# First attention's scores as three one-pass products in rounds over the four heads

### What does this kernel compute?

```python
# T = 512 tokens, C = 512, 16 heads of 32; per core one batch row
kv = (mem @ W_kv).reshape(B, Nkv, 2, HEADS, HEAD_DIM)
k = kv[:, :, 0].transpose(0, 2, 1, 3)
v = kv[:, :, 1].transpose(0, 2, 1, 3)
q = (x @ W_q).reshape(B, Nq, HEADS, HEAD_DIM).transpose(0, 2, 1, 3)
attn = softmax(jnp.einsum('bhqd,bhkd->bhqk', q, k) * SCALE)
out = jnp.einsum('bhqk,bhkd->bhqd', attn, v)
...
x = x + tanh(g_xattn[0]) * xattn(layernorm(x), ctx_1024, ...)
x = x + tanh(g_ffn[0]) * ffn(layernorm(x), ...)     # second attention, then the experts
```

### What was edited?

Queries and keys of the first attention get a main part and a rest in fp32r, and lie in the arena, which now spans the whole raw tile. ScalarE writes the main part of the keys (before, VectorE copied them) and of the queries; VectorE writes the rests, reading the banks. A step's scores are made in three rounds (main x main, rest x main, main x rest), and each round goes over the four heads; only the last round signals. Banks that were free after the main copy are now free after the rest. VectorE's order is: rest of queries 0, the four maxima of step 0, rests of queries 1 and 2, and the rest of queries 3 at the end of step 0. A semaphore of the layer norm is merged with another to make room.

```diff
--- before.py
+++ after.py
@@ -127,15 +127,15 @@
 
 
     with ExitStack() as early:
-        arena = apart(early, "arena", [P, 16384], F32R)
+        arena = apart(early, "arena", [P, E * WE], F32R)
     raw = sb("raw", [P, E * WE])
     plain = lambda at, shape: raw[:, at:at + shape[0] * shape[1]].rearrange("p (g t) -> p g t", g=shape[0])
-    qa, ka = plain(16384, (G, T)), plain(18432, (G, T))
     krb, rqb = raw[:, 16384:16384 + T], plain(18432, (G, T))
     qb, kb = plain(20480, (G, T)), plain(22528, (G, T))
     view = lambda at, shape: arena[:, at:at + shape[0] * shape[1] * shape[2]].rearrange(
         "p (a k c) -> p a k c", a=shape[0], k=shape[1])
     a_wq, a_wk, a_wv, a_wp = (view(n * 4096, (2, KC, C)) for n in range(4))
+    qa, ka = view(16384, (2, G, T)), view(20480, (2, G, T))
     b_wq = view(0, (2, KC, 2 * C))
     b_kva = view(8192, (2, KC, 2 * P))
     b_kvb = arena[:, 10240:10240 + 2 * C].rearrange("p (a c) -> p a c", a=2)
@@ -262,7 +262,7 @@
     tg_ready, res_ready = sem("tg_ready"), sem("res_ready")
     wk_main, wk_rest, wq_main, wq_rest = sem("wk_main"), sem("wk_rest"), sem("wq_main"), sem("wq_rest")
     wv_main, wv_rest, wp_main, wp_rest = sem("wv_main"), sem("wv_rest"), sem("wp_main"), sem("wp_rest")
-    a_stat, rstd_ready, xn_ready = sem("a_stat"), sem("rstd_ready"), sem("xn_ready")
+    a_stat, qk_rest, xn_ready = sem("a_stat"), sem("qk_rest"), sem("xn_ready")
     ctx_turned, ctx_main, ctx_rest = sem("ctx_turned"), sem("ctx_main"), sem("ctx_rest")
     x_turned, x_main, x_rest = sem("x_turned"), sem("x_main"), sem("x_rest")
 
@@ -406,7 +406,7 @@
             nc.gpsimd.tensor_tensor(a_wv[:, 1, part], v[:, part], a_wv[:, 0, part].bitcast(F32),
                                     ALU.subtract).then_inc(wv_rest, 1)
         pool.wait_ge(a_stat, TT + 2)
-        nc.gpsimd.tensor_tensor(rstd[:], veps[:], mhalf[:], ALU.pow).then_inc(rstd_ready, 1)
+        nc.gpsimd.tensor_tensor(rstd[:], veps[:], mhalf[:], ALU.pow).then_inc(const_ready, 1)
         for dst, src in ((bias, b_proj), (w1[:], w_ln1)):
             pool.dma_start(dst, src.partition_broadcast(P)).then_inc(wide_in, 16)
         for g in range(2, G):
@@ -417,7 +417,7 @@
         pool.wait_ge(wide_in, 2 * 16)
         pool.wait_ge(tg_ready, 1)
         nc.gpsimd.tensor_scalar(bias, bias, tgx[:, 1:2], 1.0, ALU.mult, ALU.mult).then_inc(const_ready, 1)
-        pool.wait_ge(const_ready, 5)
+        pool.wait_ge(const_ready, 6)
         pool.wait_ge(xn_ready, TT)
         for t in range(TT):
             nc.gpsimd.tensor_tensor(x_tok[:, t], x_tok[:, t], bias, ALU.add).then_inc(res_ready, 1)
@@ -592,7 +592,11 @@
     def _(act):
         def a_queries(g):
             act.wait_ge(a.q_sum, g + 1)
-            nc.scalar.activation(qa[:, g], bank[A_BANK["q"][g]], ACT.Copy, scale=HD ** -0.5).then_inc(a.q_main, 1)
+            nc.scalar.activation(qa[:, 0, g], bank[A_BANK["q"][g]], ACT.Copy, scale=HD ** -0.5).then_inc(a.q_main, 1)
+
+        def a_keys(g):
+            act.wait_ge(a.k_sum, g + 1)
+            nc.scalar.activation(ka[:, 0, g], bank[A_BANK["k"][g]], ACT.Copy).then_inc(a.k_main, 1)
 
         def b_queries(g):
             act.wait_ge(b.q_sum, g + 1)
@@ -622,9 +626,12 @@
             nc.scalar.activation(ctxT[:, 0, n, :], bank[CTX_TURN_BANK[n]], ACT.Copy).then_inc(ctx_main, 1)
         for g in range(G):
             wk_main_of(g)
+        a_keys(0)
         act.wait_ge(wv_in, 16)
         for n in range(2):
             nc.scalar.activation(a_wv[:, 0, 2 * n:2 * n + 2], v[:, 2 * n:2 * n + 2], ACT.Copy).then_inc(wv_main, 1)
+        for g in range(1, G):
+            a_keys(g)
         for n in range(KC):
             act.wait_ge(x_turned, n + 1)
             nc.scalar.activation(xT[:, 0, n, :], bank[X_TURN_BANK[n]], ACT.Copy).then_inc(x_main, 1)
@@ -835,8 +842,13 @@
             nc.vector.tensor_tensor(w[:, 1, g], src[:, g], w[:, 0, g].bitcast(F32), ALU.subtract).then_inc(rest, 1)
 
         def a_keys(g):
-            dve.wait_ge(a.k_sum, g + 1)
-            nc.vector.tensor_copy(ka[:, g], bank[A_BANK["k"][g]]).then_inc(a.k_main, 1)
+            dve.wait_ge(a.k_main, g + 1)
+            nc.vector.tensor_tensor(ka[:, 1, g], bank[A_BANK["k"][g]], ka[:, 0, g].bitcast(F32), ALU.subtract).then_inc(qk_rest, 1)
+
+        def a_queries(g):
+            dve.wait_ge(a.q_main, g + 1)
+            nc.vector.scalar_tensor_tensor(out=qa[:, 1, g], in0=bank[A_BANK["q"][g]], scalar=HD ** -0.5,
+                                           in1=qa[:, 0, g].bitcast(F32), op0=ALU.mult, op1=ALU.subtract).then_inc(qk_rest, 1)
 
         turned_rests(ctxT, CTX_TURN_BANK, ctx_main, ctx_rest)
         for g in range(G):
@@ -851,7 +863,7 @@
         last.then_inc(a_stat, 1)
         dve.wait_ge(a_stat, TT + 1)
         nc.vector.tensor_scalar(veps[:], mv[:, :, 1], EPS, None, ALU.add).then_inc(a_stat, 1)
-        dve.wait_ge(rstd_ready, 1)
+        dve.wait_ge(const_ready, 5)
         for t in range(TT):
             nc.vector.tensor_scalar(xn[:, t], x_tok[:, t], mv[:, t, 0:1], rstd[:, t:t + 1],
                                     ALU.subtract, ALU.mult).then_inc(xn_ready, 1)
@@ -920,8 +932,11 @@
         def a_row_rest(t):
             row_rest(a, t, xT[:, 1, :, cols(t)], xT[:, 0, :, cols(t)], a_bank("y", t))
 
+        a_queries(0)
         for h in range(HG):
             a_max(0, h)
+        a_queries(1)
+        a_queries(2)
         dve.wait_ge(res_ready, TT)
         for n in range(NSTEPS):
             i, g = divmod(n, G)
@@ -939,6 +954,8 @@
                 recips_copied(a, i - 1, a_bank("r", i - 1))
             if later:
                 a_max(n + 1, 3)
+            if n == 0:
+                a_queries(3)
             if i and g == 0:
                 tile_output(a, i - 1)
             if i and g == 1:
@@ -1284,7 +1301,7 @@
             return bank[at]
 
         def take_a(*key):
-            return take_place(a, A_PLACE, {4: (a.q_main, 1), 5: (a.q_main, 2), 6: (a.q_main, 3)}, key)
+            return take_place(a, A_PLACE, {4: (qk_rest, G + 1), 5: (qk_rest, G + 2), 6: (qk_rest, G + 3)}, key)
 
         def take_b(*key):
             return take_place(b, B_PLACE, {4: (b.q_main, 4), 6: (rope_read, 4)}, key)
@@ -1333,13 +1350,16 @@
         def a_scores(n):
             t, g = divmod(n, G)
             if n < G:
-                pe.wait_ge(a.q_main, n + 1)
-                pe.wait_ge(a.k_main, n + 1)
+                pe.wait_ge(qk_rest, G + n + 1)
             if n == 0:
                 pe.wait_ge(a.v_ready, TT)
-            for h in range(HG):
-                to = take_a("s", n, h)
-                pe.matmul(to, qa[head(h), g, cols(t)], ka[head(h), g, :], start=True, stop=True).then_inc(a.score_sum, 1)
+            for m, (a_, b_) in enumerate(TERMS):
+                for h in range(HG):
+                    to = take_a("s", n, h) if m == 0 else a_bank("s", n, h)
+                    last = pe.matmul(to, qa[head(h), a_, g, cols(t)], ka[head(h), b_, g, :], start=(m == 0), stop=(m == 2),
+                                     skip_group_check=True)
+                    if m == 2:
+                        last.then_inc(a.score_sum, 1)
 
         pe.wait_ge(ctx_rest, KC)
         for g in range(G):
@@ -1351,7 +1371,7 @@
             last.then_inc(x_turned, 1)
         pe.wait_ge(wv_rest, 2)
         for t in range(TT):
-            pe.wait_ge(a.k_main, t + 1)
+            pe.wait_ge(qk_rest, t + 1)
             a_values(t)
         pe.wait_ge(x_rest, KC)
         for g in range(G - 1):
@@ -1375,7 +1395,7 @@
             if i and g == 3:
                 turn_rows(a, i - 1, take_a("y", i - 1))
             if n == 1:
-                pe.wait_ge(a.q_main, G)
+                pe.wait_ge(qk_rest, 2 * G)
             if n:
                 weigh_tile(a, n - 1, TT)
         turn_recips(a, TT - 1, take_a("r", TT - 1), TT - 1)
```

### What did one profiled run look like?

One profiled execution on the slowest core, in us unless ns is written; L12 is line 12 of the kernel. 1 busy time (PEld: TensorE's weight loads), 2 busy tenths in 40 slices (PEclk: granted clock), 3 DMA queues, 4 the chain that ended last, 5 costly groups with the idle time before them and its releaser, 6 DMA issues.

```text
span 390.4 us, 7567 instructions; the slowest of 8 cores (383.3 to 390.4 us)
## 1 busy us (share of the span) xinstructions
PE 353.0 (90%) x2970; PEld 242.6 (62%) x2970; DVE 197.4 (51%) x465; ACT 175.5 (45%) x443; POOL 172.8 (44%) x138
## 2 busy tenths in 40 slices
PE   2799999999999999999999898998799699999980
PEld 2578776766676799766767666777544344444440
DVE  0573088979788634247775756537625135111110
ACT  2524489868685502446776656224012123223220
POOL 3066390164462313517962501105504366766753
PEclk9999999999999999999999998999989899999996
DMA  6992032000000001022971000970239656556534
GB/s 169 291 291 87 0 111 109 2 2 2 2 3 2 3 3 26 2 107 71 286 293 52 29 0 29 289 252 0 73 118 261 159 93 97 79 94 96 82 43 49
DMA packets 11186, 36.63 MB, mean 94 GB/s; under 512 B 1472, under 2 KB 6352, under 8 KB 9104
## 3 DMA queue, kind: packets, MB, share of 16 engines
q1 hardware_dynamic: 4800, 26.70, 21.1%
q0 software_dynamic: 5776, 8.41, 13.6%
q10 hardware_dynamic: 576, 1.05, 0.7%
HBM read 30.12 MB, written 6.03 MB: 93 GB/s over the span
## 4 chain that ended last, share of the span: by engine, by line
PE 63%; DMA 11%; ACT 10%; DVE 5%; POOL 4%; issue 4%; SPq 1%; POOLq 1%; DVEq 0%
PE banks L91 15%; PE banks L1612 9%; PE banks L1295 7%; PE banks L1323 6%; PE banks L1632 5%; ACT prob L654 5%; DMA x_tok<-in_x 4%; DMA probT<-rows_table,cs 4%; PE banks L1342 4%; ACT probT L649 3%; PE banks L1489 3%; PE banks L1307 3%; PE banks L1492 2%; PE banks L1315 2%; DMA out<-probT,cs 2%
## 5 line engine op out<-in xcount | busy, mean ns | idle before, releaser
L870 DVE TENSOR_REDUCE neg_max<-banks 128x1 f32<-128x512 f32 (+3 forms) x128 | 71.3, 580 | 39.9 <-PE banks L1342 22.0
L654 ACT ACTIVATE prob<-banks,neg_max 128x512 f32<-128x512 f32 (+3 forms) x128 | 77.4, 612 | 10.1 <-DVE neg_max L870 9.8
L555 POOL DMA_INDIRECT out<-probT,cs x30 | 46.9, 1563 | 34.7 <-DMA out<-probT,cs 22.4
L1612 PE MATMUL banks<-raw,probT 128*128 128x512 f32 (+1 forms) x120 | 56.2, 613 | 0.7 <-ACT probT L777 0.7
L1295 PE MATMUL banks<-ident,prob 128*128 128x128 f32 x416 | 55.7, 280 | 1.1 <-ACT prob L654 0.2
L1295 PEld LDWEIGHTS banks<-ident,prob 128*128 128x128 f32 x416 | 44.7, 141 | 17.2 <-ACT prob L654 7.7
L649 ACT ACTIVATE probT<-banks 128x512 f32<-128x512 f32 (+3 forms) x64 | 33.3, 521 | 37.3 <-PE banks L1295 37.2
L91 PE MATMUL banks<-xT,arena 128*128 128x256 f32 (+1 forms) x276 | 42.4, 309 | 0.0
L91 PEld LDWEIGHTS banks<-xT,arena 128*128 128x128 f32 x276 | 37.6, 190 | 4.6 <-issue 2.1
L875 DVE COPY probT<-banks 128x512 f32<-128x512 f32 (+3 forms) x64 | 37.0, 580 | 2.9 <-PE banks L1295 2.6
L1612 PEld LDWEIGHTS banks<-raw,probT 128*128 128x128 f32 x120 | 22.5, 197 | 23.9 <-issue 22.8
(11 more groups left out here) (205 smaller groups left out, 531.2 us busy)
## 6 DMA issues: line engine op xcount, KB each, us to landing
raw<-in_routed SPq DMA_DIRECT2D x8, 1536.0 KB, 14.2
stage<-in_Wq SPq DMA_DIRECT2D x2, 1024.0 KB, 6.1
stage<-in_ctx SPq DMA_DIRECT2D x1, 1024.0 KB, 6.1
prob<-in_W_k SPq DMA_DIRECT2D x2, 512.0 KB, 11.2
v<-in_W_v SPq DMA_DIRECT2D x1, 1024.0 KB, 15.6
x_tok<-in_x SPq DMA_DIRECT2D x1, 1024.0 KB, 17.3
stage<-in_W_q SPq DMA_DIRECT2D x2, 512.0 KB, 20.3
stage<-in_W_proj SPq DMA_DIRECT2D x1, 1024.0 KB, 18.4
```

Source lines behind the costliest of these rows:

```text
L555: nc.gpsimd.indirect_dma_start(out[n], bass.IndirectOffsetOnAxis(ap=scatter_at[:, k:k + 1], axis=0), o_rows[:, k % 2, SIDES[n]], None, com ...
L654: nc.scalar.activation(prob[:, n % 2, h, 0:width], at[:, 0:width], ACT.Exp, bias=neg_max[:, n % 2, h:h + 1], accum_out=exp_sum[:, t, head_ ...
L870: nc.vector.tensor_reduce(neg_max[:, n % 2, h:h + 1], at[:, 0:width], AX_X, ALU.max, negate=True).then_inc(s.max_done, 1)
L1612: last = pe.matmul(bank[2 + k % 2], x_cols[:, k % 2, c], block_weights(k, c * C), start=(c == 0), stop=(c == KC - 1))
```

### What were the times without the change?

| | us |
|---|---|
| median of 3 runs | 393.43 (390.88 to 395.53) |
| the profiled execution | 392.25 |
| its slowest core's span (core 5) | 390.4 |
| spans of the 8 cores | 383.3 to 390.4 |
| granted TensorE clock of the cores | 0.979 to 0.989 |
| TensorE matmuls busy | 353.0 (90%) |
| VectorE busy | 197.4 (51%) |
| ScalarE busy | 175.5 (45%) |
| GpSimd busy | 172.8 (44%) |

### What happened to the run time?

Change in run time: +0.83%.

The kernel after takes 397.75 us (median of 18 runs), the kernel before 394.12 us (median of 18 runs beside them). The ratio is 1.0083, 95% interval 1.0058 to 1.0109: slower by 3.3 us or 0.8%, where 0.3% faster was forecast. Both medians hold some slow executions of over 400 us (in the changed kernel's, groups of four cores show a lower granted clock), and all ratios here leave such executions out, which makes this one that of 396.83 to 393.49 us. The time lies within the range that was forecast, but it moved the other way.

What follows compares the result with a forecast made beforehand. From about 48 to 125 us a TensorE and ScalarE loop was taken to set each step, TensorE hardly idle. 3 us off and 2 us on, about 1 us gained: 392.3 us, range 388.0 to 399.0.

Steps and rivals of the forecast that it cites:

- The forecast's gain: a group of scores falls from 1.07 to 0.85 to 0.90 us: TensorE's score groups: eight records (1.07 to 1.14 us) become three one-pass bunches of four, lasting 0.85 to 0.90 us.
- the rival that twelve weight loads would not overlap: Score groups on TensorE take 1.6 us each; 0.5 us in 15 groups plus 2 us: 402 us; slower by over 1%: 0.23.
- The forecast's gain again: 0.2 us in each of some 15 groups, 3 us: First attention's TensorE and ScalarE loop: shorter score groups take about 0.2 us off some 15 groups, 3 us together.
- The forecast's cost: 2 us once, where rests 1 and 2 hold up the second scores: First step: second scores wait for VectorE's four maxima and two rests until near 52.7 us, not 50.66: about 2 us lost.
- The rests later in the first step are hidden or cost tenths.: VectorE's rests later in the first step, after those of queries 1 and 2: hidden, or costing tenths of a us.
- The keys' move from VectorE to ScalarE lies under the value projections.: Ahead of the first attention: moving the keys to ScalarE is hidden under the value projections; no size given.

### Why the forecast of a small gain was wrong

**The main cause.** The change was slower because VectorE's rests of the queries stand in its instruction order where the first steps' chain runs: the second scores waited for two of them (1.5 us of idle TensorE), the fourth for a third. With only those rests added to the kernel before, and its old products kept, it took 398.56 us (ratio to the kernel before 1.0116, 1.0078 to 1.0155). With the whole change but the rests of queries 1 and 2 ahead of the first four maxima, and that of queries 3 two maxima later, it took 395.04 us (1.0007, 0.9974 to 1.0040), against 1.0083 (1.0058 to 1.0109) of the change itself. In the first attention, on the median of the cores, the rests cost 3.1 us (120.11 to 123.22 us with them alone) and the shorter groups gave back 1.85 us (to 121.37 us with the whole change). The forecast had 2 and 3 us for these two, so both terms of its sum were off, and together they turned its sign.

**The forecast's gain: a group of scores falls from 1.07 to 0.85 to 0.90 us.** Right. It fell to 0.90 us, and the rival that twelve weight loads would not overlap (1.6 us a group) is out: the twelve loads cover 0.53 us together. (That rival's own terms, 0.5 us in 15 groups and 2 us, give 402.9 us, not 402.) TensorE: Matmul & The Clock Gate of the Trainium skill gives in its section on LDWEIGHTS a load time of columns / 1.2 in ns, 107 ns for 128 columns; twelve in a row would be 1.28 us, an estimate, and this trace shows them done in less than half of that, although it records 183 ns for each. The same page says in its section The mechanism, on packing small matmuls, that loads overlap running matmuls when their row groups differ, and with that the trace agrees: in it the loads overlap each other as well.

**The forecast's gain again: 0.2 us in each of some 15 groups, 3 us.** Mis-sized, and one of the two steps that turned the sum. A group was 0.17 us shorter, and only three of a tile's four groups lie on the chain: in the step whose chain goes through the reciprocals, the normalised output and its projection nothing is won. A tile of four steps went from 22.03 to 21.54 us, from one projection's start to the next, which is close to 3 x 0.17. Against the kernel with the rests alone, whose groups are the old ones, the first attention was 1.85 us shorter, not 3. Against the kernel before, 1.3 us of that shows from the fourth scores on (1.1 us up to the sixteenth, 0.2 us behind them).

**The forecast's cost: 2 us once, where rests 1 and 2 hold up the second scores.** The mechanism was right, and for these two rests the size as well: with the rests alone the third scores came 9.31 us behind the first instead of 7.23, 2.1 us later. In the change the second scores came 4.13 us behind the first for 2.69, and their group was itself drawn out (1.56 us, where such a group takes 0.97), as one of its banks was not free until the second rest had read it.

**"The rests later in the first step are hidden or cost tenths."** Too low, and the other one: the sum put them at nothing. The rest of queries 3 waits for ScalarE's main part, which stands behind the eight exponentials of two steps, and VectorE holds the third step's maxima behind it. Those began 2.2 us behind their scores, where they had begun 1.2 us behind them; ScalarE idled 0.75 us for them, and the fourth scores waited 1.1 us, 0.25 us before. Third to fourth scores took 5.0 us for 4.3, in the change and with the rests alone: 0.7 us. Another 0.3 us was lost behind the fourth scores with the rests alone; which instruction costs it is open. With all rests the first to fourth scores took 14.0 us in the change for 11.6, 2.4 us more.

**Not foreseen: the clock.** On three of eight cores TensorE's granted clock was half (1.2 of 2.4 GHz) for 3.4 us behind its wait for the second scores, and these cores took 1.1 us more up to the fourth scores. Over the three kernels with this wait it came on 9 of 24 cores, and over the three without it, the kernel before among them, on none of 24. A kernel's time is that of its slowest core, so it weighs where it hits that one; in the profile of the change the slowest two cores (394.0 and 392.7 us) did not have it, and what it adds to the measured time is not shown.

**"The keys' move from VectorE to ScalarE lies under the value projections."** Wrong for the first keys; the sum had this at nothing too. ScalarE waits for their sum ahead of the value weights' main part, GpSimd's rests of these come later, and the layer norm's power (its reciprocal root) stands behind them on GpSimd: 4.32 us behind the landing of x, the norm's input, for 3.18, and the first scores 0.7 us later. VectorE's variance operation on 128x4 elements lasted 1.27 us instead of 0.17 and ended as GpSimd's rests did; SBUF — State Buffer of the Trainium skill, section SBUF: two separate sides, tells of a port pair that VectorE and GpSimd share by an exclusive lock, and the trace agrees (23.99 and 23.95 us on core 0). With the first keys moved behind the value weights the power was back at 3.17 us, but the time showed no fall (1.0123, 1.0068 to 1.0178), so this is a shown delay and not a shown part of the loss.

**What stays open.** The profiles' medians over the cores put 1.3 us of the loss into the first attention, 0.7 us ahead of it and 1.6 us behind it, where not a line was changed. That last part took between 218.9 and 223.3 us in the six kernels profiled here, all with the same code there, in one profile each. The granted clock differs there as well: leaving out the last microseconds, it was half for 24 us summed over the eight cores before and for 48 us in the change (on core 0, the stretch from 300 to 320 us has a mean of 1.00 before and 0.83 after). The kernel with the rests earlier, at the time of before, had 27 us of it, and the one with both reorderings 48 us. One profile each can't tell whether that is the change or chance, and no run tells whether the change has a share in the 1.6 us. With both reorderings (rests earlier, first keys behind the value weights) the first attention was left 1.6 us earlier than before, and the time was still not below before (1.0031, 0.9998 to 1.0064).

### What carries over to other kernels?

A split product moves work from the engine with the products to the one that makes the rests, and it is the order of that engine's queue, in the first step above all, that decides whether the gain is kept. List for every new instruction what it waits for and what stands behind it on its engine: one that waits long ahead of a maximum costs its wait, while the same one put into idle time costs little (three instructions moved were worth 0.8% here, by the two ratios to the kernel before). And count a saving only in the groups that lie on the chain: here three of four.

### What did the runs show of the hardware?

Four products of 32 rows in their own quarters of the partitions run side by side in one-pass form as in full precision: twelve loads of 183 ns each cover 0.53 us, and from the start of a group of 4 x 3 one-pass products of 512 columns to TensorE's next work it is 0.90 us, from that of 4 full precision products 1.07 us. So full precision costs only a fifth more than three one-pass products in this form. Two short waits in the first steps (1.5 us before the second scores, and another inside their group) were followed by 3.4 us at half clock on 9 of 24 cores; on the 24 cores of the kernels without them it did not come there.
